# A two-layer vision tower: attention's first turned images and query product moved into the first feed-forward, mixing's first steps and the last pairs reordered

## What was changed

- Mixing, image 2: its convolution (twelve pieces) is spread differently: three pieces before `ln1_b(2)`, one before `ln2_b(2)`, two in step 1, four in step 2 and the last two late in step 2.
- Mixing, ScalarE: the turned probabilities of image 0 are copied before `high_part(2)` and not in step 1.
- Mixing, TensorE: in step 1 three of the five value products come before the turn of image 2; in step 2 the pointwise product of image 4 comes after the value products.
- Both feed-forwards: the last pair is projected image by image into two of the `hid_ps` banks, added image by image, and in the second one stored image by image.
- First feed-forward: around the last pair TensorE turns images 0 and 1 for attention and makes the query product of image 0; ScalarE copies them. `kt` and `qt` now lie in the free accumulator `wte_acc`. Attention begins at t = -1 and leaves those three out.

```diff
@@ -498,10 +498,10 @@
                 if back2:
                     add_to_h(k - 2)
                 for j in range(3):
-                    if k == 1:
-                        convolve(2, 2 + 2 * j, 4 + 2 * j)
-                    elif k == 2 and j < 2:
-                        convolve(2, 8 + 2 * j, 10 + 2 * j)
+                    if k == 1 and j == 2:
+                        convolve(2, 4, 6)
+                    elif k == 2 and j > 0:
+                        convolve(2, 4 + 2 * j, 6 + 2 * j)
                     elif run == 3 and part > 0:
                         at = 4 * (part - 1) + j
                         convolve(3, at, at + (2 if j == 2 else 1))
@@ -514,6 +514,8 @@
                     row_max(k, q, j)
                 if ahead1:
                     low_part(k + 1, 1 - q)
+                if k == 2:
+                    convolve(2, 10, TAP_STEPS)
                 if ahead2:
                     ln1_a(k + 2, q)
                 if ahead1:
@@ -571,10 +573,11 @@
             scale_0(1, 1)
             inverse_sum(0, 0)
             ln1_a(2, 0)
+            convolve(2, 0, 3)
             ln1_b(2, 0)
             ln2_a(2, 0)
+            convolve(2, 3, 4)
             ln2_b(2, 0)
-            convolve(2, 0, 2)
             for k in range(1, B):
                 step(k, k % 2, k + 2 < B, k + 1 < B, k > 0, k > 1)
             for k in (B - 2, B - 1):
@@ -691,9 +694,10 @@
             act.wait_ge(quad1_in, 32)
             tap0(2)
             relu(2)
+            take_probs_t(0)
             high_part(2, 0)
             for k in range(1, B):
-                step(k, k % 2, k + 2 < B, k + 1 < B, k > 0)
+                step(k, k % 2, k + 2 < B, k + 1 < B, k > 1)
             take_probs_t(B - 1)
 
         @block.tensor
@@ -760,9 +764,9 @@
                         ins = nc.tensor.transpose(ring[j][:, L * i:L * i + L], probs[:, q, HG * j + i, :], ident[:])
                     ins.then_inc(pt_in_bank, 1)
 
-            def value_products(k, q, used):
+            def value_products(k, q, used, pieces=range(5)):
                 pe.wait_ge(xs_lo_ready, k + 1)
-                for j in range(5):
+                for j in pieces:
                     lo, hi = G_COLS[j]
                     b = G_BANK[j]
                     wait_bank(b, used[b] + (1 if j >= 3 else 0))
@@ -788,11 +792,15 @@
                 b0, b1, b2 = 2 * k - 1, 3 * k - 1, 3 * k - 1
                 scores(k, q)
                 transpose_probs(k - 1, 1 - q, (b0, b1, b2))
-                if ahead2:
+                if ahead2 and k != 2:
                     pointwise(k + 2, q)
+                if k == 1:
+                    value_products(1, 1, (b0 + 1, b1 + 1, b2 + 1), range(3))
                 if ahead1:
                     transpose_xn(k + 1, 1 - q, k > 1)
-                value_products(k, q, (b0 + 1, b1 + 1, b2 + 1))
+                value_products(k, q, (b0 + 1, b1 + 1, b2 + 1), range(3, 5) if k == 1 else range(5))
+                if k == 2:
+                    pointwise(4, 0)
                 if ahead1:
                     pe.wait_ge(xs_lo_ready, k + 2)
                 else:
@@ -861,7 +869,7 @@
 NEXP = 5
 HD = D // H
 ROWS = 4
-XBUF, AHEAD = 5, 3
+XBUF, KBUF, AHEAD, TURNED, ASKED = 5, 3, 3, 2, 1
 GR = H // ROWS
 GF = ROWS * HD
 GROUP_STACK = (0, 0, 1)
@@ -987,10 +995,14 @@
             aqk_in_bank = sem("aqk_in_bank")
             mvo_in_bank = sem("mvo_in_bank")
             aqk_ready = sem("aqk_ready")
+            mvo_ready = sem("mvo_ready")
             a_stats, a_mv, a_rstd, xp = keep["att_stats"], keep["att_mv"], keep["att_rstd"], keep["att_xp"]
             aggr_step, var_ready = keep["att_aggr_step"], keep["att_var_ready"]
             a_rstd_ready, xp_ready = keep["att_rstd_ready"], keep["att_xp_ready"]
-            aqk, mvo = keep["att_aqk"], keep["att_mvo"]
+            aqk, mvo, kt, qt = keep["att_aqk"], keep["att_mvo"], keep["att_kt"], keep["att_qt"]
+            heads_turned, kt_ready = keep["att_x_in_bank"], keep["att_kt_ready"]
+            q_in_bank, qt_ready = keep["att_q_in_bank"], keep["att_qt_ready"]
+            TURN_BANKS, ASK_BANK = (cls_ps, x_ps[0]), x_ps[1]
 
         block = ctx.enter_context(nc.Block())
         BREAK = NPAIR - 4
@@ -1028,10 +1040,13 @@
                 sp.wait_ge(res_stored, 16 * NCLS)
             else:
                 out_v = io["out"].rearrange("b l d -> l b d")
-                with sp.Fori(0, NPAIR) as u:
+                with sp.Fori(0, NPAIR - 1) as u:
                     sp.wait_ge(h_added, u + 1)
                     sp.dma_start(out_v[:, bass.ds(u * PAIR, PAIR), :], h[:, bass.ds(u * PAIR, PAIR), :]).then_inc(stored, 16)
-                sp.wait_ge(stored, 16 * NPAIR)
+                for i in range(PAIR):
+                    sp.wait_ge(h_added, NPAIR + i)
+                    sp.dma_start(out_v[:, B - PAIR + i, :], h[:, B - PAIR + i, :]).then_inc(stored, 16)
+                sp.wait_ge(stored, 16 * (NPAIR - 1 + PAIR))
 
         @block.gpsimd
         def _(pool):
@@ -1117,6 +1132,15 @@
                 nc.vector.tensor_tensor(hp, out_ps[:, :, 0:D], hp, ALU.add).then_inc(half_added, 1)
                 dve.wait_ge(half_added, u + 1)
                 nc.vector.tensor_tensor(hp, out_ps[:, :, D:2 * D], hp, ALU.add).then_inc(h_added, 1)
+
+            def add_last(i):
+                if first:
+                    dve.wait_ge(b2_added, NPAIR)
+                dve.wait_ge(out_ready, NPAIR + i)
+                hi = h[:, B - PAIR + i, :]
+                nc.vector.tensor_tensor(hi, hid_ps[i][:, 0:D], hi, ALU.add).then_inc(half_added, 1)
+                dve.wait_ge(half_added, NPAIR + i)
+                nc.vector.tensor_tensor(hi, hid_ps[i][:, D:2 * D], hi, ALU.add).then_inc(h_added, 1)
 
             def variance(k):
                 nc.vector.bn_stats(a_stats[:], h[:, k, :])
@@ -1258,7 +1282,8 @@
                 if first and u == NPAIR - 1:
                     centre_heads(2)
                     variance(3)
-            add_to_h(NPAIR - 1)
+            for i in range(PAIR):
+                add_last(i)
 
         @block.scalar
         def _(act):
@@ -1323,8 +1348,16 @@
                                          scale=SCALE).then_inc(aqk_ready, 1)
                 if first and u == FOLD_AT + 2:
                     act.wait_ge(mvo_in_bank, 1)
-                    nc.scalar.activation(mvo[:, 0, :], cls_ps[:, 0:D], ACT.Copy)
-                    nc.scalar.activation(mvo[0:PACK[1], 1, :], cls_ps[0:PACK[1], D:2 * D], ACT.Copy)
+                    nc.scalar.activation(mvo[:, 0, :], cls_ps[:, 0:D], ACT.Copy).then_inc(mvo_ready, 1)
+                    nc.scalar.activation(mvo[0:PACK[1], 1, :], cls_ps[0:PACK[1], D:2 * D], ACT.Copy).then_inc(mvo_ready, 1)
+                if first and u == NPAIR - 1:
+                    for k in range(TURNED):
+                        act.wait_ge(heads_turned, k + 1)
+                        nc.scalar.activation(kt[k][:].rearrange("m g l -> m (g l)"), TURN_BANKS[k][:, 0:GR * L],
+                                             ACT.Copy).then_inc(kt_ready, 1)
+                    act.wait_ge(q_in_bank, 1)
+                    nc.scalar.activation(qt[0][:].rearrange("m g l -> m (g l)"), ASK_BANK[:, 0:GR * L],
+                                         ACT.Copy).then_inc(qt_ready, 1)
 
             gelu(0, 0, 0)
             gelu(0, 0, 1)
@@ -1380,6 +1413,21 @@
                         ins = nc.tensor.matmul(out_ps[:, i, 0:D], gl[q][:, c, t], w2[:, c, 0, :], start=False,
                                                stop=(c == HJ - 1), skip_group_check=True)
                 ins.then_inc(out_ready, 1)
+
+            def project_last(u, q):
+                pe.wait_ge(gelu_ready, u * 3 + 3)
+                pe.wait_ge(g_hi, u * 3 + 3)
+                for i in range(PAIR):
+                    t = slice(L * i, L * i + L)
+                    for c in range(HJ):
+                        nc.tensor.matmul(hid_ps[i][:, 0:2 * D], gh[q][:, c, t], w2[:, c].rearrange("f s d -> f (s d)"),
+                                         start=(c == 0), stop=False, skip_group_check=True)
+                    if i == 0:
+                        pe.wait_ge(g_lo, u * 3 + 3)
+                    for c in range(HJ):
+                        ins = nc.tensor.matmul(hid_ps[i][:, 0:D], gl[q][:, c, t], w2[:, c, 0, :], start=False,
+                                               stop=(c == HJ - 1), skip_group_check=True)
+                    ins.then_inc(out_ready, 1)
 
             def transpose_classes():
                 pe.wait_ge(c_xf_ready, 2)
@@ -1451,7 +1499,15 @@
                 unit = 2 * (u - UNIT0)
                 if first and 0 <= unit < 2 * NEXP:
                     class_hidden(unit)
-                project(u, q)
+                if first and u == NPAIR - 1:
+                    turn_heads(0)
+                    turn_heads(1)
+                if u < NPAIR - 1:
+                    project(u, q)
+                else:
+                    project_last(u, q)
```

(39 more changed lines are left out.)

## What the kernel has to compute

```python
h = tok(x)                       # depthwise 7-tap convolution, pointwise product, layernorm, relu
h = h + attn0(layernorm(h))      # 12 heads over all 192 features, causal softmax, output product
h = h + ffn0(layernorm(h))       # 6 class tokens by gated experts, the others gelu(x W1 + b1) W2 + b2
h = h + attn1(layernorm(h))      # 12 heads of 16 features, softmax, output product
h = h + ffn1(layernorm(h))       # gelu(x W1 + b) W2
```

## Baseline

| | before |
|---|---|
| median of 3 runs | 989.7 us (987.06 to 989.99) |
| the profiled execution's own time | 986.65 us |
| its span, first to last instruction | 984.8 us |
| mean granted TensorE clock | 0.990 |
| TensorE busy | 935.9 us (95%) |
| VectorE busy | 744.6 us (76%) |
| ScalarE busy | 587.9 us (60%) |
| GpSimd busy | 355.1 us (36%) |
| one value product of mixing (line 770), mean | 395 ns |

### Profiler output for the unedited kernel

The page is one execution under the profiler, slowest core; times in us unless marked ns, Lnnn a source line. Parts: engine busy times, 40 slices in busy tenths (PEclk is TensorE's granted clock), DMA queues, the critical chain, the costliest instruction groups (busy, mean ns, idle before and its releaser), DMA issues. The chain is left out here.

```text
span 984.8 us, 23877 instructions
## 1 busy us (share of the span) xinstructions
PE 935.9 (95%) x9194; PEld 828.6 (84%) x9194; DVE 744.6 (76%) x2231; ACT 587.9 (60%) x1826; POOL 355.1 (36%) x279
## 2 busy tenths in 40 slices
PE   3889999999999999999999899997999999899997
PEld 2678888888888887888888899997888888699997
DVE  7887788888888877866846866564788888687874
ACT  2565775756756656576565466352666676575663
POOL 2356678667655443544623221231101121021110
PEclk9999999999999999999999999998999999999999
DMA  7658968977870000000004700001100000000101
GB/s 185 153 123 154 180 120 173 180 145 158 168 145 10 2 1 2 2 1 2 2 1 87 191 1 2 1 6 34 28 2 3 3 2 3 2 17 25 33 25 33
DMA packets 29131, 59.24 MB, mean 60 GB/s; under 512 B 3430, under 2 KB 20890, under 8 KB 28764
## 3 DMA queue, kind: packets, MB, share of 16 engines
q0 software_dynamic: 7056, 38.54, 19.8%
q1 hardware_dynamic: 21964, 19.18, 8.0%
HBM read 54.27 MB, written 3.15 MB: 58 GB/s over the span
## 5 line engine op out<-in xcount | busy, mean ns | idle before, releaser
L612 ACT ACTIVATE probs<-s_ps,nmax 128x128 f32<-128x128 f32 x384 | 141.5, 435 | 3.6 <-DVE nmax L411 3.4
L1276 ACT ACTIVATE gf_f<-hid_ps_f,b 128x256 f32<-128x256 f32 x192 | 79.7, 466 | 81.9 <-PE hid_ps_f L1363 80.6
L606 ACT ACTIVATE probs_t<-ring 128x512 f32<-128x512 f32 x96 | 50.4, 597 | 128.8 <-PE ring L760 128.8
L284 POOL TENSOR_TENSOR rstd<-mv,nhalf 128x1 f32<-128x1 f32 x32 | 59.9, 1871 | 159.9 <-DVE mv L373 159.9
L411 DVE CUSTOM_DVE_ANT_0 s_ps<-s_ps,mask 128x128 f32<-128x128 f32 x384 | 99.0, 320 | 14.7 <-PE s_ps L734 13.6
L298 POOL TENSOR_TENSOR probs<-probs,rinv 128x1536 f32<-128x1536 f32 x32 | 91.6, 2863 | 45.6 <-DVE rinv L419 45.6
L612 ACT ACTIVATION_READ_ACCUMULATOR probs<-s_ps,nmax 128x1 f32 x384 | 105.6, 275 | 0.0
L357 DVE SCALAR_TENSOR_TENSOR conv<-x_pad,taps,conv 96x512 f32<-96x512 f32 (+1 forms) x108 | 102.0, 965 | 1.8 <-ACT conv L628 1.8
L1040 POOL TENSOR_TENSOR rstd_f<-mv_f,nhalf 128x2 f32<-128x2 f32 x28 | 28.4, 1013 | 192.6 <-DVE mv_f L1092 192.6
L620 ACT ACTIVATE g<-ring 128x512 f32<-128x512 f32 (+1 forms) x160 | 93.0, 609 | 1.6 <-PE ring L774 1.6
L1110 DVE TENSOR_TENSOR gl_f<-gf_f,gh_f 128x512 fp32r<-128x512 f32 x96 | 66.7, 701 | 36.0 <-ACT gh_f L1281 34.8
(11 more groups left out here) (222 smaller groups left out, 2586.0 us busy)
## 6 DMA issues: line engine op xcount, KB each, us to landing
wte_acc<-in_wte POOLq DMA_DIRECT2D x49, 768.0 KB, 10.4
cls_a<-in_a SPq DMA_DIRECT2D x10, 576.0 KB, 10.9
out<-h SPq DMA_DIRECT2D x16, 192.0 KB, 2.0
x_pad<-in_x SPq DMA_DIRECT2D x2, 768.0 KB, 16.2
g<-in_w_o SPq DMA_DIRECT2D x1, 1152.0 KB, 6.3
g<-in_w_o SPq DMA_DIRECT2D x2, 576.0 KB, 9.7
raw<-in_ffn_w SPq DMA_DIRECT2D x2, 576.0 KB, 5.9
x_pad<-in_x SPq DMA_DIRECT2D x4, 192.0 KB, 6.8
```

What stands on the lines that cost most here:

```text
L612: ins = nc.scalar.activation(probs[:, q, i, :], s_ps[:, j, L * (i % HG):L * (i % HG) + L], ACT.Exp, bias=nmax[:, q, i:i + 1], scale=-1.0, ...
L1276: ins = nc.scalar.activation(gf[:, c, :], hid_ps[i][:, T2 * (c % 2):T2 * (c % 2) + T2], ACT.Gelu, bias=b1[:, c:c + 1])
```

## Forecast, written ahead of the run

TensorE is busy for 95% of the span, so time can only come from where it stands still or runs slow. 3.5 + 4.2 + 1.8 = 9.5 us off 989.7 us gives 980.2 us, between 976.5 and 985.5.

## Timing with the edit

Faster: a run takes 1.4% less time than it did.

The kernel takes 975.4 us after the change (median of four runs, 972.6 to 976.3) against 989.0 us before it (987.1 to 990.0, now of four runs, where the 989.7 us were of three). The ratio is 0.9861, with an interval of 0.9839 to 0.9883: 11.6 to 15.9 us less. The profiled executions took 972.6 us and 986.65 us, with spans of 970.8 us and 984.8 us, which is 14.0 us apart.

What follows compares the result with a forecast made beforehand.

Steps and rivals of the forecast that it cites:

- Opening of mixing: Mixing's steps 1 and 2: shorter waits and fewer slow matmuls, less a loss before step 3; net 3.5 us less.
- the term of step 1: Mixing, step 1: copying the weights first and starting three of five value products before the turn gives about 1.5 us.
- that of step 2: Mixing, step 2: pointwise product behind the value products removes the 1.96 us wait and eight slow matmuls; 3.5 us.
- In step 3, 1.5 us were to be lost again: Mixing: the fourth image's later statistics delay GpSimd's normalisation, which feeds TensorE's transposes of step 3; 1.5 us charged.
- Boundary to attention: First feed-forward to attention: chain moved around the last pair, its wait gone, last addition for one image; net 4.2 us less.
- the chain less its matmuls: Start of attention: 3.92 us from first turn to first scores, against about 1.7 us for two turns and a query product.
- its own four terms: Feed-forward to attention: 3.92 us chain, 1.77 us wait, about 1.7 us of matmuls put in, 0.4 us of last addition.
- End: Last pair of second feed-forward: 1.33 us wait goes, halved addition and store give about 0.5 us; 1.8 us less.
- The way to the other side: Mixing's 30 steps each slip 0.4 us by a GpSimd chain, eating the 9.5 us: 992 us; chance of slower 0.02.

## Looking back

### Why the prediction was right in direction and wrong in its size

The forecast was 980.2 us, with a range from 976.5 us; it came to 975.4 us. The direction was right, and the size was 9.5 us where 13.7 us were measured. The main cause of the 13.7 us is the boundary from the first feed-forward to attention, 7.5 us of the 14.0 us between the traces. Of these, 4.2 us are the waits and the work taken out of it, about as forecast, and 3.3 us are TensorE's clock, which the forecast put at nothing there. Compared at full clock, the new order is worth some 8 us in the traces (1.6 us in mixing, 4.2 us at the boundary, 2.4 us at the end). The rest is the clock: 3.3 us at the boundary, 1.5 us in mixing and 1.2 us in the first feed-forward. (Mixing also began 0.3 us later in the trace after.)

**Opening of mixing: forecast 3.5 us, 3.8 us with this part alone (2.0 to 4.7 us).** The total was met, but the term of step 1 was twice too large, and that of step 2 rests in part on a slow stretch that isn't always there, so part of this is luck. Counted from mixing's first turn, which every trace has at 19.7 to 20.2 us:

| traces | first product of attending, step 1 | first scores of step 4 | granted clock low |
|---|---|---|---|
| old mixing, two | 33.4 us | 72.6 us | in steps 1 and 2 |
| old mixing, three | 33.4 us | 71.1 us | ahead of step 1 |
| new mixing, one | 32.7 us | 69.5 us | nowhere up to step 4 |
| new mixing, one | 32.8 us | 69.6 us | ahead of step 1 |

In step 1, copying the turned probabilities first and starting three value products before the turn of image 2 was put at 1.5 us and brought 0.7 us, since a later value product now waits 1.33 us for ScalarE. A low clock in step 1 cost nothing at all (33.4 us either way): TensorE had to wait there anyway. In step 2, the late pointwise product was put at 3.5 us, for the wait of 1.96 us and eight slow value products. From the first product of attending in step 1 to the scores of step 3 the kernel before took 24.2 us and the kernel after takes 20.6 us, 3.6 us less. But the old mixing took 22.65 us there in the three traces whose clock was not low in step 2. So 2.1 us are the order of the work, and 1.5 us are slow matmuls, which the forecast took from one trace as if every execution had them. In step 3, 1.5 us were to be lost again and 1.17 us were (15.05 us and then 16.22 us from scores to scores), with the wait for GpSimd's normalisation that was named. With filler in the old mixing's two waits nothing changed (986.6 us against 986.7 us), so it isn't shown that those waits bring the clock down, and whether the new order keeps it up stays open.

**Boundary to attention: forecast 4.2 us, measured 7.5 us.** This is the step that failed. The forecast took the 3.92 us from attention's first turn to its first scores, a chain that ran mostly at half clock, as a fixed length. The sum then stopped at the first scores and put the slow matmuls behind them at nothing. The row of those scores showed it: 24 matmuls in 1.66 us, which take 0.95 us at full clock. With turns of the identity put into the boundary's gaps, and neither work nor waits moved, the kernel took 3.9 us less than before (984.1 us against 988.0 us), and in its trace the boundary was 3.3 us shorter at a granted clock of 1.00: 1.0 us up to attention's first scores and 2.3 us behind them. That is the missing term. It isn't chance of one execution: in all three traces of kernels that leave the boundary as it was, the clock is low there for some 10 us or more.

From the second half of pair 14's projection to attention's scores of image 4:

| kernel | stretch | granted clock |
|---|---|---|
| before | 32.72 us | 0.84 |
| before, with filler in mixing | 32.72 us | 0.84 |
| only mixing changed | 34.31 us | 0.80 |
| before, with filler at the boundary | 29.42 us | 1.00 |
| last pairs alone, mixing as before | 27.04 us | 1.00 |
| all but mixing | 26.42 us | 0.94 |
| after | 25.21 us | 1.00 |

From the fourth row to the fifth, the removed wait and the shorter last addition bring 2.4 us, where 1.77 and 0.4 us were forecast. From the fifth to the last, the turned images and the query product bring 1.8 us, where the chain less its matmuls, 3.9 less 1.7 us, was forecast; at full clock the whole chain takes only 2.96 us. Together they are 4.2 us. The forecast wrote the same number, but its own four terms add up to 4.4 us (3.92 + 1.77 - 1.7 + 0.4), so the match to the tenth is luck. The images turned ahead are what the change looks largest by, and they are its small part: with the last pairs image by image and nothing turned ahead, the kernel took 980.0 us, with all but mixing's part 978.8 us.

The Trainium skill says of this clock, in "TensorE: Matmul & The Clock Gate", Part 1, that half rate is the default and that activity releases it ("the default state is throttled, and activity releases the throttle"). By that rule the filler should hold the clock up. The trace agrees: 1.00 over the whole boundary, where the kernel before had 0.65 and then 0.53.

**End: forecast 1.8 us, measured 2.4 us.** The mechanism was right and a size was off. From the second half of pair 14's projection to the end of the span are 10.2 us before (974.56 to 984.8) and 7.8 us after (963.00 to 970.8). TensorE's last matmul ends 1.55 us sooner after that point (6.48 and 4.93 us), where 1.33 us were forecast for the wait; the term of 0.5 us for the halved addition and store was in fact 0.9 us.

**Not forecast: 1.2 us inside the first feed-forward.** There both kernels do the same work, and in the trace before, the granted clock fell to 0.51 from 552 to 555 us; after the change it was 1.00 in the corresponding stretch. TensorE was busy much alike ahead of it in both (1.57 and 1.92 us of two stretches of 3 us before, 1.75 and 1.73 us after). The low stretch stands in four of the seven traces of this study, all with the same work there, so it is chance of single executions and not the change, and a comparison of two traces counts it in.

**The way to the other side** was that the late pointwise product might delay every one of the 30 steps, a wait for GpSimd each time. It didn't: the lead was 2.79 us at step 4 and 2.81 us at the end of mixing, and from step 4 to 300 us TensorE has no idle time in either trace.

### What to carry to other kernels

Before a stretch of trace goes into a sum, look whether its matmuls ran at full clock: compare the row of one group with the same group elsewhere. A chain measured at half clock is too long in the rows, and the work behind it is too. At the boundary, filling the idle time won this back (3.9 us with no work moved); in mixing it won nothing: a low clock in step 1 cost nothing there, and the one low stretch of that trace lay elsewhere. So before slow matmuls are counted as a gain, look into a second execution for whether they are there again, and whether TensorE has to wait behind them anyway. Where TensorE stands still several times in a row, removing the longest wait may do most: that brought 8.0 us here, with the end's share. Turning two images and asking one query ahead brought 1.8 us on top in the traces, and 1.2 us by the medians.

### What the runs showed of the hardware

The clock fell at this boundary after idle times none of which was longer than 1.77 us. In the kernel before it fell at about 681 us, after 1.77, 1.58 and 0.67 us, with TensorE busy for 3.65 of the 6 us ahead of 680 us. With only mixing changed, and the same work at the boundary, it fell at about 672 us, some 1.2 us behind the wait of 1.77 us. In the kernel with the last pairs alone 1.18, 0.67 and 0.58 us remained, and it didn't fall in the traced execution.

Whether the clock falls varies between executions of one kernel: the mean granted clock was 0.986 to 0.993 over the 16 runs of the kernel before, whose times were 985.0 to 989.9 us, and 0.995 to 0.998 after the change. The three runs at 0.986 took 989.7 us on the mean and the two at 0.993 took 985.7 us, so 0.001 of clock goes with some 0.6 us. By this estimate the difference of the mean clocks, 0.989 before and 0.996 after, is worth some 4 us, about what the forecast lacked (13.7 less 9.5 us); single runs go together so, which doesn't show each fall's price. The Trainium skill, in "TensorE: Matmul & The Clock Gate", Part 1, calls the number of slow matmuls at a kernel's start "run-variable"; these runs show such variation in the middle of a kernel, and none of them is used here to show it at the start. If every microsecond at half clock cost half a microsecond, the clock would cost the kernel before 11.1 us (0.0112 of 988 us) and the kernel after 3.9 us; this is an upper bound, since TensorE isn't always busy. A comparison of single traces of such kernels is uncertain by some microseconds for this reason alone.
